# Memory attention: score parts spread over the moving tiles by direct SBUF transfers, 36 an item, in place of a round trip through DRAM

## What was changed

The round trip is left out. SyncE takes each part from `staged` in SBUF directly to the rows of `mov_e`, with the source repeated over groups or halves by a stride of zero. Before, an item had 6 stores to DRAM, a wait for their landing, and 16 transfers from DRAM into `mov_e`. Now it has 36 transfers in two groups: 12 that fill the first two of the eight groups (6 of 32 rows x 2, 6 of 8 rows x 2), and 24 that fill the other six (6 of 32 rows x 6, 18 of 8 rows x 2). TensorE waits for the first 12 ahead of chunk 0 and for the other 24 ahead of chunk 8, where it waited ahead of chunks 0, 8, 16 and 24. ScalarE may overwrite `staged` once all 36 of the item before have landed, where it waited for the six stores.

```diff
--- before.py
+++ after.py
@@ -1464,8 +1464,6 @@
         staged = s.sb("staged", [P, 3, TK], BF16)
         mov_d = [s.sb(f"mov_d{p}", [P, TK], BF16) for p in range(2)]
         mov_e = [s.sb(f"mov_e{p}", [120, 8, 2, TK], BF16) for p in range(2)]
-        firsts = nc.dram_tensor("me_firsts", (2, 3, 32, TK), BF16).ap()
-        seconds = nc.dram_tensor("me_seconds", (8, 3, 8, TK), BF16).ap()
         raw, weight = s.sb("raw", [P, 4, TK]), s.sb("weight", [P, 4, TK])
         kvT = s.sb("kvT", [P, TK])
         q, v = s.sb("q", [D, TK]), s.sb("v", [TP, TILES, D])
@@ -1478,7 +1476,7 @@
         folded, made = s.sem("folded"), s.sem("made")
         table_in = [s.sem(f"table_in{p}") for p in range(4)]
         wq_in, wo_in = s.sem("wq_in"), s.sem("wo_in")
-        scattered, spread = s.sem("scattered"), [s.sem(f"spread{p}") for p in range(4)]
+        spread = [s.sem(f"spread{p}") for p in range(2)]
         e_made, d_made, exped, masked, used = (s.sem(n) for n in ("e_made", "d_made", "exped", "masked", "used"))
         waited_v, waited_t, waited_p, waited_s = (s.sem(f"waited_{n}") for n in "vtps")
         sims_made, sims_kept, chosen, z_ready = (s.sem(n) for n in ("sims_made", "sims_kept", "chosen", "z_ready"))
@@ -1514,22 +1512,19 @@
 
                 sp.wait_ge(block_kept, 4 * m + 3)
                 sp.sem_inc(waited_s, 1)
-                for pair in range(4):
-                    reach(sp, spread[pair], 64 * m)
-                    sp.sem_inc(waited_s, 1)
-                for part in range(3):
-                    sp.dma_start(firsts[:, part], staged[0:KEYS, part, :]).then_inc(scattered, 16)
-                for part in range(3):
-                    sp.dma_start(seconds[:, part], staged[KEYS:P, part, :]).then_inc(scattered, 16)
-                sp.wait_ge(scattered, 96 * m + 96)
-                for pair in range(4):
-                    two = slice(2 * pair, 2 * pair + 2)
+                for group in (slice(0, 2), slice(2, 8)):
+                    quarter = spread[0] if group.start == 0 else spread[1]
                     for half in range(2):
-                        sp.dma_start(mov_e[b % 2][0:96, two, half, :],
-                                     firsts[half].rearrange("a i t -> (a i) t").unsqueeze(1)
-                                     .to_broadcast([96, 2, TK])).then_inc(spread[pair], 16)
-                        sp.dma_start(mov_e[b % 2][96:120, two, half, :],
-                                     seconds[two].rearrange("g a x t -> (a x) g t")).then_inc(spread[pair], 16)
+                        for part in range(3):
+                            n = group.stop - group.start
+                            sp.dma_start(mov_e[b % 2][32 * part:32 * part + 32, group, half, :],
+                                         staged[32 * half:32 * half + 32, part, :].unsqueeze(1)
+                                         .to_broadcast([32, n, TK])).then_inc(quarter, 16)
+                    for one in range(group.start, group.stop):
+                        for part in range(3):
+                            sp.dma_start(mov_e[b % 2][96 + 8 * part:104 + 8 * part, one, :, :],
+                                         staged[KEYS + 8 * one:KEYS + 8 * one + 8, part, :].unsqueeze(1)
+                                         .to_broadcast([8, 2, TK])).then_inc(quarter, 16)
 
             def pieces(h, two):
                 for p in two:
@@ -1621,8 +1616,10 @@
         def _(pe):
             def find_e(m, b, c):
                 k = CHUNKS * m + c
-                if c % 8 == 0:
-                    pe.wait_ge(spread[c // 8], 64 * m + 64)
+                if c == 0:
+                    pe.wait_ge(spread[0], 16 * 12 * (m + 1))
+                elif c == 8:
+                    pe.wait_ge(spread[1], 16 * 24 * (m + 1))
                 reach(pe, exped, k - 1)
                 nc.tensor.matmul(e_bank[:, c % 2, 0:TK], pick_e[:, c % 2, :], mov_e[b % 2][:, c // 4, c // 2 % 2, :],
                                  start=True, stop=True).then_inc(e_made, 1)
@@ -1823,7 +1820,8 @@
             def keep_block(m, b, part, src):
                 act.wait_ge(block_made, 4 * m + part + 1)
                 if part == 0:
-                    reach(act, scattered, 96 * m)
+                    reach(act, spread[1], 16 * 24 * m)
+                    reach(act, spread[0], 16 * 12 * m)
                 dst = staged[:, part, :] if part < 3 else mov_d[b % 2][:]
                 nc.scalar.copy(dst, src[:, 0:TK]).then_inc(block_kept, 1)
```

## The computation

```python
def _L1_ffn_ref(x, Wq_pk, pk_keys, Wq, keys_table, values_table, Wo):
    def _pk(x, Wq_pk, pk_keys):
        q = (x @ Wq_pk).reshape(b, n, P, HEADS, DIM_KEY).transpose(2, 0, 1, 3, 4)
        sim = jnp.einsum('pbnhd,pkhd->pbnhk', q, pk_keys)
        scores, idx = jax.lax.top_k(sim, PK_TOPK)
        index = (idx[0][..., :, None] + idx[1][..., None, :] * NUM_KEYS).reshape(b, n, HEADS, PK_TOPK * PK_TOPK)
        score = (scores[0][..., :, None] + scores[1][..., None, :]).reshape(b, n, HEADS, PK_TOPK * PK_TOPK)
        final_scores, pk_idx = jax.lax.top_k(score, FINAL_TOPK)
        final_indices = jnp.take_along_axis(index, pk_idx, axis=-1)
        return jax.nn.softmax(final_scores, axis=-1), final_indices
    q = (x @ Wq).reshape(b, n, HEADS, DIM) * DIM ** (-0.5)
    kv_scores, indices = _pk(x, Wq_pk, pk_keys)
    ind = indices + offsets                      # offsets: head * 4096
    k = jnp.einsum('bnhk,bnhkd->bnhd', kv_scores, keys_table[ind])
    v = jnp.einsum('bnhk,bnhkd->bnhd', kv_scores, values_table[ind])
    ...                                          # causal softmax attention with q, k, v, then Wo
```

## Baseline

| | |
|---|---|
| median of 3 runs | 6754.19 us (6745.13 to 6754.43) |
| the profiled execution | 6757.52 us, span 6755.5 us |
| TensorE matmuls busy | 5340.8 us, 79% of the span |
| VectorE, ScalarE, GpSimd busy | 72%, 36%, 12% |
| first and last `find_e` matmul | 1962.0 and 5366.1 us |
| from one `find_e` matmul to the next, in undisturbed chunks without other matmuls | 1.23 us (3016.43 to 3017.66) |
| ScalarE copy into `staged` | 557 ns, three an item |
| DMA over the span | 179.08 MB, mean 27 GB/s |

### One profiled run, no edit

How to read it: one execution, slowest core, us unless ns; L and a number is a source line. 1 busy time by engine, 2 the same in 40 slices (tenths; PEclk the granted TensorE clock), 3 DMA queues, 4 the chain that set the end, 5 groups by cost and what they waited for, 6 DMA issues and landing times. The chain is left out here.

```text
span 6755.5 us, 109203 instructions
## 1 busy us (share of the span) xinstructions
PE 5340.8 (79%) x32505; PEld 3072.4 (45%) x32505; DVE 4895.5 (72%) x13563; ACT 2428.0 (36%) x5684; POOL 820.2 (12%) x1046
## 2 busy tenths in 40 slices
PE   2565663344659999999999999999999888877868
PEld 1222233222534444444444444444444478866767
DVE  8698998554668888788787787878788554556653
ACT  3323210000224444444444444444444422223333
POOL 2000000676011000001000000100000000002000
PEclk6687875667769999999999999999999955578979
DMA  0000000000011111211112111111121100000000
GB/s 7 2 0 0 0 17 2 4 5 4 2 41 41 44 50 50 57 41 44 50 41 56 52 41 54 41 54 41 47 60 41 34 4 5 5 6 5 0 11 6
DMA packets 202382, 179.08 MB, mean 27 GB/s; under 512 B 45490, under 2 KB 195956, under 8 KB 201460
## 3 DMA queue, kind: packets, MB, share of 16 engines
q1 hardware_dynamic: 192628, 170.53, 9.5%
q0 software_dynamic: 9216, 2.08, 0.5%
HBM read 147.30 MB, written 25.22 MB: 26 GB/s over the span
## 5 line engine op out<-in xcount | busy, mean ns | idle before, releaser
L1644 PE MATMUL me_kv<-me_weight,me_table 128*128 128x484 f32 x4096 | 2104.3, 596 | 0.0
L1916 DVE SCALAR_TENSOR_TENSOR me_weight<-me_d_bank,me_raw 128x484 f32<-128x484 f32 x2048 | 1346.0, 657 | 671.0 <-PE me_d_bank L1635 400.2
L1816 ACT ACTIVATE me_raw<-me_e_bank 128x484 f32<-128x484 f32 x2048 | 1173.1, 573 | 1375.1 <-PE me_e_bank L1627 1352.1
L1627 PE MATMUL me_e_bank<-me_mov_e,me_pick_e 120*128 120x484 bf16 x2048 | 770.1, 376 | 164.7 <-DMA me_mov_e<-me_seconds 158.1
L1644 PEld LDWEIGHTS me_kv<-me_weight,me_table 128*128 128x128 f32 x4096 | 717.2, 193 | 238.0 <-ACT me_kvT L1849 42.1
L1635 PE MATMUL me_d_bank<-me_mov_d,me_pick_d 128*128 128x484 bf16 x2048 | 767.2, 375 | 5.3 <-DVE me_weight L1916 5.1
L1627 PEld LDWEIGHTS me_e_bank<-me_mov_e,me_pick_e 120*128 120x128 bf16 x2048 | 201.1, 98 | 659.1 <-issue 509.9
L1635 PEld LDWEIGHTS me_d_bank<-me_mov_d,me_pick_d 128*128 128x128 bf16 x2048 | 205.1, 100 | 638.4 <-issue 484.8
L1198 PE MATMUL gw_sums<-gw_spread,gw_row_hot 128*121 128x320 f32 x576 | 201.9, 519 | 274.0 <-DVE gw_spread L1247 274.0
L2193 PE MATMUL rc_sum<-rc_a,rc_w 128*128 128x16 bf16 x11568 | 355.8, 174 | 67.6 <-issue 53.0
L2193 PEld LDWEIGHTS rc_sum<-rc_a,rc_w 128*128 128x128 bf16 x11568 | 347.7, 104 | 85.8 <-issue 59.6
(11 more groups left out here) (636 smaller groups left out, 8859.3 us busy)
## 6 DMA issues: line engine op xcount, KB each, us to landing
me_mov_e<-me_firsts SPq DMA_DIRECT2D x512, 181.5 KB
me_mov_e<-me_seconds SPq DMA_DIRECT2D x512, 45.4 KB
me_table<-in_memory SPq DMA_DIRECT2D x32, 512.0 KB, 4.3
me_firsts<-me_staged SPq DMA_DIRECT2D x192, 60.5 KB
me_seconds<-me_staged SPq DMA_DIRECT2D x192, 60.5 KB
gw_src_rows<-src_table,gw_src_at POOLq DMA_INDIRECT x144, 2.4
gw_dst_rows<-dst_table,gw_dst_at POOLq DMA_INDIRECT x144, 2.3
gt_dst_i<-in_L_ffn_edge_index SPq DMA_DIRECT2D x1, 1024.0 KB, 4.9
```

Source lines behind the costliest of these rows:

```text
L1627: nc.tensor.matmul(e_bank[:, c % 2, 0:TK], pick_e[:, c % 2, :], mov_e[b % 2][:, c // 4, c // 2 % 2, :], start=True, stop=True).then_inc(e_ ...
L1644: ins = nc.tensor.matmul(kv[:, b % 2, 0:TK], table[:, c, :], weight[:, c % 4, :], start=(c == 0), stop=(c == CHUNKS - 1))
L1816: nc.scalar.activation(raw[:, c % 4, :], e_bank[:, c % 2, 0:TK], ACT.Exp).then_inc(exped, 1)
L1916: nc.vector.scalar_tensor_tensor(out=weight[:, c % 4, :], in0=d_bank[:, c % 2, 0:TK], scalar=15.5, in1=raw[:, c % 4, :], op0=ALU.is_le, op ...
```

## Measured

The edit cost 3.1% of the run time.

| | before | after |
|---|---|---|
| median | 6749.66 us (6744.11 to 6754.43, 4 runs) | 6956.48 us (6949.34 to 6966.55, 4 runs) |
| ratio, 95% interval | | 1.0308 (1.029 to 1.0326) |
| span of the profiled execution | 6755.5 us | 6947.3 us |
| DMA over the span | 179.08 MB | 155.33 MB |
| HBM read | 147.30 MB | 28.35 MB |

The account below looks back on a forecast made before the run. TensorE was taken to set the pace in memory attention, waiting once an item: 2.5 + 1.7 = 4.2 us, about 270 us over 64 items, counted as 3.4 us, about 215 us. Forecast 6550 us, range 6490 to 6700.

Parts of the forecast that it names:

- What bounds the stage, and what the pause costs: Memory attention: TensorE sets the pace; its wait costs 2.5 us an item plus up to 1.7 us of lost clock.
- predicted gain of about 200 us: Memory attention, 64 items: up to 4.2 us an item, about 270 us; counted as 3.4 us, about 215 us.
- The wait at chunk 0 vanishes: First group of twelve transfers lands by 3017.3 to 3019.1; the wait vanishes or shrinks to some tenths of a us.
- 2.67 us had been put for the landing: Time from the fourth spreading transfer's issue (3018.55) to the matmul's start (3021.22) before, reused for both new groups.
- No wait, or under 1 us, at chunk 8: Second group, 24 transfers, lands at 3028 to 3033.5, needed at 3028.7 at the earliest; no wait or under 1 us.
- 36 x 0.45 to 0.6 us of issue: SyncE's issue time for all 36 transfers of an item, counted from 3009.2, with 2.67 us of landing added.
- the 9.8: Time from chunk 0's start at 3018.9 to chunk 8's need, 3028.7 at the earliest, later by the attention's own matmuls.
- counter case: Transfers from SBUF cost say 0.8 us each; second wait 5 us or more with its own clock loss; slower, chance 0.10.
- The strongest way to the other side: At 0.8 us a transfer from SBUF, groups land at 3021.5 and 3040.7; about 6900 us; slower, chance 0.10.

## Review

### Why the prediction was wrong

The prediction was 6550 us, faster; the kernel takes 6956.48 us against 6749.66 us before. The main cause: SyncE issues the 36 transfers of an item one behind the other, with their source in SBUF at about 0.75 us each, 26.8 us in all, and TensorE waits ahead of chunk 8 for the last of them. Its data is there some 4.2 us too late in 59 of the 64 items. With the same 36 transfers and a wait ahead of chunk 8 for only the 24 that have been issued by then, the kernel took 6564.28 us, 0.9691 of before; with the wait left coarse and the 18 small transfers of the second group merged into 3 that write the same bytes (with the second keys of one group in place of six) it took 6573.84 us, 0.9704 of before.

**What bounds the stage, and what the pause costs: right.** The prediction said that TensorE sets the pace, that it waits once an item for the moving tiles (158.1 us in all), and that a low clock behind the wait costs as much as 1.7 us more, 0.9 us on average. In the 63 items behind the first in the kernel before, the 8 us behind the pause show a granted clock of 1.0 in 27 and of 0.79 in 36, which is some 0.96 us an item lost. With both costs gone the predicted gain of about 200 us was there: 6770.96 to 6564.28 us on the same chip, with the same 36 transfers and a wait ahead of chunk 8 for only 24 of them.

**The wait at chunk 0 vanishes: right, with little to spare.** The twelve transfers of the first group took 8.2 us to issue, 0.69 us each, where 0.45 to 0.6 had been put. Chunk 0 started on time all the same, 1.8 us after the last of these issues, so their data had landed by then, where 2.67 us had been put for the landing (behind the last of all 36 issues it took 1.5 us). The dearer issues were made up for by the shorter landing, which was luck.

**No wait, or under 1 us, at chunk 8: the step that failed.** It was the price of an issue in the term "36 x 0.45 to 0.6 us of issue" that was too low. The upper bound of 0.6 us stood a little below what the old stores (from SBUF) took, 0.55 and 0.63 us from start to start, and the lower one near what the old loads (from DRAM) took, 0.42 us; the new transfers read SBUF and write SBUF, and cost on average 0.64 us (32 rows, two groups wide), 0.75 us (8 rows) and 0.83 us (32 rows, six groups wide). That is 26.8 us instead of 16 to 22. Measured from the first issue, the second group lands at 28.3 us. Chunk 8 needs it at about 24 us: in the item from 3016.20 on, chunk 0 starts at 3026.24, chunk 7 at 3037.84, and chunk 8 could have started near 3040.3, as it stands 2.48 us behind chunk 7 where nothing holds it up. So there are 4.2 us of pause, where the old one was 2.5 us. With 1.5 us for the landing, the 36 issues could have cost 0.63 us each ((24.1 - 1.5) / 36) and still come in time; they cost 0.75. The prediction put the deadline at 9.8 us behind chunk 0, later by the attention's own matmuls, and gave that "later" no size, though its own latest landing, 3033.5, lay 4.8 us behind 3028.7. This part held: without a pause chunk 8 starts a median of 14.1 us behind chunk 0, 4.3 us later than the 9.8. The trace of before held the deadline (15.8 us from chunk 0 to chunk 8 in the median, with the slow clock in it), and 36 x 0.6 = 21.6 us plus the landing of 2.67 us that was put makes 24.3 us, which leaves no room at all.

**How far it goes: the clock too.** The prediction gave the pause at chunk 8 a clock loss of its own only in its counter case. After the change the 8 us behind each of the 59 pauses ahead of chunk 8 (3.9 us or more) show a granted clock of 0.63 to 0.83, mostly near 0.79 or near 0.65, 2.3 us lost a pause on average, over twice what it was. Matmul busy time in the stage rose by 83 us, and idle time by 112 us: together the 195 us by which the stage grew. The clock's part is over 40% of the loss. Against the kernel that waits for only 24 ahead of chunk 8 the stage is 390 us longer, 252 us of it idle time and 138 us slower matmuls.

**The strongest way to the other side: it is what happened.** It said 0.8 us an issue and 6900 us, at a chance of 0.10. Measured: 0.75 us on average and 6956.48 us. In that case the first group was to be late too, which it was not, and the pause at chunk 8 to be 5 us or more, where it was 4.2 us; the clock's share made up for it. What made it likelier than that was in the change itself: 36 issues stand in a single queue and one coarse wait asks for the last one. Taking the round trip away shortened the way of the first data, and the coarser wait lengthened that of the data that counts.

The page "Perfetto Trace Analysis" of the Trainium skill, section "What "DMA-bound" means", says that a kernel can be bound by the sequencer that issues DMAs, that its track is then solid with DMA slices, and that this time is descriptor generation, not moving of data. The trace agrees for SyncE's queue in each item: 26.8 us of issues with hardly a gap, at a DMA share of 0.11 over the last 10 us of them. What an issue does in its time the trace does not show. The page "DMA: Bandwidth & Descriptors" of the Trainium skill, section "Issuing engines are not separate DMA queues", says that the time to initiate a DMA is usually small beside the DMA itself. Here the measurement is the other way for the 36 together: 26.8 us of issues, 0.75 us each, and the last data 1.5 us behind the last issue.

What stays open: why an issue with its source in SBUF is dearer than one from DRAM. With the same 36 transfers from a copy in DRAM an issue took a median of 0.299 us (8 rows) and 0.428 us (32 rows), against 0.686 and 0.608 us from SBUF, and the kernel took 6546.18 us in its one run; this shows that it is so for these shapes, not by what mechanism.

### What to carry to other kernels

Count the issues of a chain and price each by the nearest row of the same source and destination memory; the queue that issues is an engine with a busy time of its own, and bytes say little about it. Then ask for every wait which transfer it needs and which it asks for: here the grain of one semaphore wait was worth about 6% between two kernels with the same transfers (1.0308 and 0.9691 of the time of the kernel before). A pause of TensorE is to be counted with the slow matmuls behind it.

### What the runs showed of the hardware that was not expected

- The cost of one issue on SyncE's queue depends on the source: for 8 rows x 2 a median of 0.686 us from SBUF and 0.299 us from DRAM, for the 32-row ones 0.608 and 0.428 us. It does not follow the transfer's own size. The first three 32 x 6 transfers took a median of 0.62, 0.61 and 0.60 us, as the 32 x 2 ones did, the next three 0.84, 1.08 and 1.00 us, and the two 8 x 2 ones behind them 0.81 and 1.12 us, before the issues fell back to 0.69 us. With the small transfers merged, the 8 x 12 ones in the same two places took 0.80 and 1.15 us, for six times the bytes, and the third 1.51 us. Whether the larger transfers just ahead make an issue longer is not shown.
- The granted clock in the 8 us behind a pause of 1.9 to 3.1 us fell in 36 of 63 items of the kernel before, and behind one of 3.9 to 7.5 us in each of the 59 of the kernel after.
- Repeated reads of the same SBUF rows by DMA did not slow TensorE: in the kernel whose chunk 8 waits for only 24 of the 36 transfers a matmul of the moving tiles took a median of 369 ns, as before, and the whole stage 3209 us with 18 us of idle time.
